# ScalarE's penalty in place of TensorE's mask product for every unit of the first FFN, one transfer for graph A's adjacency, and new orders

### Which function is being tuned?

```python
x = x + relu(concat([ln(x), (adj / rowsum(adj)) @ ln(x)]) @ W + b)          # first graph layer
e = argmax(ln(x) @ router_w.T + router_b)                                    # one of 32 experts, hidden 32
x = x + relu(relu(ln(x) @ W1[e] + b1[e]) @ W2[e] + b2[e])                    # first FFN
att = sigmoid(s1[:, None] + s2[None, :] + att_b) * adj * masks               # second graph layer
x = x + (att / rowsum(att)) @ h
x = x + sum over the best 2 of 8 experts of w_e * (gelu(xn @ W1[e] + b1[e]) @ W2[e] + b2[e])   # second FFN, hidden 256
```

### What was edited?

Units 0 to 7 get ScalarE's penalty like the rest: the mask product, its weights, the two filler products ahead of it, the first half's own one-hot choice (`first_choice`) and the bf16 identity made on VectorE go; the identity comes by a DMA. The sign is now turned once, in the rounding of the first FFN's up weights, in place of in the halves of x. Graph A's adjacency comes as one transfer of 1 MB right behind A's x, and B's x as one of 256 KB behind it. The orders of TensorE, ScalarE and VectorE change; GpSimd's in one place. In the diff, cut to its core:

```diff
@@ sync
             load_x(eng, A, 0)
             load_x(eng, A, 1)
-            load_adj(eng, A, 0)
-            load_x(eng, B, 0)
-            load_x(eng, B, 1)
-            load_adj(eng, A, 1)
+            load(eng, adj[A][:, :, :], adj_d[A], adj_in[A][0])
+            load(eng, xs[B][:, :, :], x_d[B], x_in[B][0])
             load(eng, later[:, 0:EARLY_N], later_d[:, 0:EARLY_N], early_in)
+            load(eng, ident_b, consts_d[:, 0:P], choice_in)
             load(eng, raw_0up[:, :], w0up_d, w0up_in)
@@ tensor, up_products(n)
-                if FAR_FIRST <= n and kind == "K":
-                    need("far_ok", far_ok, n - FAR_FIRST + 1)
-                elif n >= 2:
-                    eng.wait_ge(hid_ok, n - 1)
                 if kind == "K":
+
+                    need("far_ok", far_ok, n + 1)
...
-                last = three(up[n % 2][:, at], [w[:, u * P:(u + 1) * P] for w in w],
-                             [x[g][:, at] for x in (xt_h, xt_l)], kind == "F" or n < FAR_FIRST, n >= FAR_FIRST)
-                if n >= FAR_FIRST:
-                    last.then_inc(up_ps, 1)
-                elif n >= FAR_FIRST - 2:
-
-                    mm(up[n % 2][:, HALF[1]], warm[:, 0:P], warm[:, 0:HN], start=False, stop=True, skip_group_check=True)
-
-            def take_out(n):
-
-                u, at = UNITS[n][2], part_of(n)[0]
-                need("masks_ok", masks_ok, 1)
-                need("first_choice_ok", first_choice_ok, 1)
-                mm(up[n % 2][:, at], off_w[:, u, :], sel0_t[A][:, at], start=False, stop=True, skip_group_check=True
-                   ).then_inc(up_ps, 1)
+                three(up[n % 2][:, at], [w[:, u * P:(u + 1) * P] for w in w],
+                      [x[g][:, at] for x in (xt_h, xt_l)], kind == "F", True).then_inc(up_ps, 1)
@@ tensor, the order where the first FFN starts
             gather0(B, 0)
+            turn_choice0(A, 0)
             gather0(B, 1)
-            turn_first_choice()
+            up_products(0)
             turn(1, A, 1)
-            up_products(0)
-            take_out(0)
             up_products(1)
-            take_out(1)
+            score_weights()
+            down0(0)
+            up_products(2)
+            down0(1)
+            up_products(3)
+            down0(2)
             route0(A, 1)
-            up_products(2)
-            take_out(2)
-            up_products(3)
-            take_out(3)
-            down0(0)
             up_products(4)
-            take_out(4)
+            down0(3)
@@ scalar
             def far(n):
 
                 _, g, u, h = UNITS[n]
+                need("warm_ps", warm_ps, 1)
                 need("numbers_ok", numbers_ok, 1)
-                need(f"who_rep_ok{g}", who_rep_ok[g], spread_of(g, h))
-                need("hid_ok", hid_ok, n - 1)
+                need(f"who_rep_ok{g}", who_rep_ok[g], h + 1)
+                if n >= 2:
+                    need("hid_ok", hid_ok, n - 1)
...
             hi(1, A, 0)
-            up0_rounded(1)
-            first_choice0()
+            choice0(A, 0)
+            far(0)
+            far(1)
+            activate(0)
+            far(2)
+            activate(1)
+            far(3)
+            activate(2)
             whole(1, A, 1)
-            activate(0)
-            activate(1)
+            far(4)
+            activate(3)
             hi(1, A, 1)
@@ vector
             normed(1, A, 0)
+            expert_numbers()
             aggregated(A, 1)
+            best_one(A, 0)
             layer_stats(1, A, 1)
             lo(1, A, 0)
             up0_rest(0)
-            best_one(A, 0)
             normed(1, A, 1)
+            own(B)
             up0_rest(1)
-            own(B)
-            expert_numbers()
-            best_one(A, 1)
-            lo(1, A, 1)
             aggregated(B, 0)
```

More of the change, by code:

```diff
@@ L179, in spot @@
             return wide[g][:, BANK:BANK + HN] if h else tr[g][:, 0:HN]
-        ident_in, first_in, early_in, later_in, w0up_in, w0dn_in, w1up_in, w1dn_in = (
-            sem(n) for n in ("ident_in", "first_in", "early_in", "later_in", "w0up_in", "w0dn_in",
+        ident_in, first_in, early_in, later_in, choice_in, w0up_in, w0dn_in, w1up_in, w1dn_in = (
+            sem(n) for n in ("ident_in", "first_in", "early_in", "later_in", "choice_in", "w0up_in", "w0dn_in",
                              "w1up_in", "w1dn_in"))
-        x_in = [sems(f"x_in{h}") for h in range(HALVES)]
-        adj_in = [sems(f"adj_in{h}") for h in range(HALVES)]
+        x_in = [[sem(f"x_in{h}_a") for h in range(HALVES)], [sem("x_in_b")] * HALVES]
+        adj_in = [[sem("adj_in_a")] * HALVES, [sem(f"adj_in{h}_b") for h in range(HALVES)]]
         out_done = sems("out_done")
         pool_set, scores_ps, scores_ok = (sem(n) for n in ("pool_set", "scores_ps", "scores_ok"))
-        numbers_ok, masks_ok, ident_b_ok, first_choice, first_choice_ps, first_choice_ok = (
-            sem(n) for n in ("numbers_ok", "masks_ok", "ident_b_ok", "first_choice", "first_choice_ps", "first_choice_ok"))
+        warm_ps, numbers_ok = sem("warm_ps"), sem("numbers_ok")
         w0up_hi, w0up_ok, w1up_hi, w1up_ok = (sem(n) for n in ("w0up_hi", "w0up_ok", "w1up_hi", "w1up_ok"))
@@ L219, in part_of @@
             return (slice(0, N), range(NT)) if h is None else (HALF[h], range(h * HT, (h + 1) * HT))
[L221 to L228, removed]
         def waiter(eng):
@@ L333, in _ @@
             inv_std(2, A, 1)
+            inv_std(2, B, 0)
             inv_std(3, A, 0)
             inv_std(3, A, 1)
-            inv_std(2, B, 0)
             ratio(A)
@@ L356, in keep_warm @@
                 for i in range(products):
-                    mm(up[i % 2][:, :], warm[:, 0:P], warm[:, :], start=True, stop=True)
+                    last = mm(up[i % 2][:, :], warm[:, 0:P], warm[:, :], start=True, stop=True)
+                last.then_inc(warm_ps, 1)
             def turn(l, g, h):
@@ L364, in turn @@
                 if l == 0:
-                    eng.wait_ge(x_in[h][g], 16)
+                    eng.wait_ge(x_in[g][h], 16)
                 else:
@@ L426, in route0 @@
                 last.then_inc(lg0_ps[g], 1)
[L428 to L434, removed]
             def turn_choice0(g, h):
-                need("ident_b_ok", ident_b_ok, 1)
-                eng.wait_ge(who_ok[g], spread_of(g, h))
+                need("choice_in", choice_in, 16)
+                eng.wait_ge(who_ok[g], h + 1)
                 for t in range(HT):
@@ L455, in up_products @@
                 else:
+                    eng.wait_ge(hid_ok, n - 1)
                     need(f"xt_lo{g}", xt_lo[g], 2 * HALVES)
@@ L594, in _ @@
             gather0(B, 0)
+            turn_choice0(A, 0)
             gather0(B, 1)
-            turn_first_choice()
+            up_products(0)
             turn(1, A, 1)
-            up_products(0)
-            take_out(0)
             up_products(1)
-            take_out(1)
-            route0(A, 1)
-            up_products(2)
-            take_out(2)
-            up_products(3)
-            take_out(3)
-            down0(0)
+            score_weights()
[4 more added lines that the diff above has]
+            down0(2)
+            route0(A, 1)
             up_products(4)
-            take_out(4)
+            down0(3)
             up_products(5)
-            score_weights()
+            down0(4)
             turn_choice0(A, 1)
-            take_out(5)
             up_products(6)
-            take_out(6)
-            down0(1)
+            turn(1, B, 0)
+            down0(5)
             up_products(7)
-            down0(2)
-            take_out(7)
-            down0(3)
+            down0(6)
+            route0(B, 0)
             up_products(8)
-            down0(4)
-            down0(5)
+            down0(7)
             up_products(9)
-            down0(6)
+            down0(8)
             up_products(10)
-            down0(7)
-            turn(1, B, 0)
+            down0(9)
             up_products(11)
-            down0(8)
+            down0(10)
             up_products(12)
-            route0(B, 0)
-            down0(9)
+            down0(11)
             up_products(13)
-            down0(10)
-            down0(11)
+            turn(1, B, 1)
             down0(12)
             up_products(14)
+            turn(2, A, 0)
+            turn_choice0(B, 0)
             up_products(15)
-            turn_choice0(B, 0)
             down0(13)
@@ L647, in _ @@
             route0(B, 1)
-            turn(2, A, 0)
+            project1(A, 0)
             down0(16)
             up_products(18)
+            up_products(19)
             down0(17)
-            up_products(19)
+            turn_choice0(B, 1)
             turn(2, A, 1)
-            project1(A, 0)
+            down0(18)
+            up_products(20)
             project1(A, 1)
-            up_products(20)
-            turn_choice0(B, 1)
+            up_products(21)
+            down0(19)
             first_score(A)
-            down0(18)
-            down0(19)
```

(204 more changed lines are left out.)

72 lines of the change are left out of this document (17 added, 55 removed).

### What does the profiler show before the change?

The page is one execution under the profiler, slowest core; times in us unless marked ns, Lnnn a source line. Parts: engine busy times, 40 slices in busy tenths (PEclk is TensorE's granted clock), DMA queues, the critical chain, the costliest instruction groups (busy, mean ns, idle before and its releaser), DMA issues.

```text
span 121.1 us, 2493 instructions; the slowest of 8 cores (120.5 to 121.1 us)
## 1 busy us (share of the span) xinstructions
PE 114.8 (95%) x887; PEld 105.9 (87%) x887; DVE 79.5 (66%) x345; ACT 73.7 (61%) x149; POOL 19.9 (16%) x41
## 2 busy tenths in 40 slices
PE   5996899999999999999999999999999999999990
PEld 2486789999999999999989999889988999999990
DVE  0416899999986748798894592886497004858172
ACT  4470461669999999999786685357746552223500
POOL 5220242583220200024220000040020000000000
PEclk9999999999999999999999999999999999999999
DMA  3699999820000000000000000000000000002002
GB/s 118 139 247 286 334 307 313 311 122 0 5 3 0 0 0 5 0 3 0 5 0 0 0 0 5 0 0 0 0 3 3 5 0 0 0 0 88 4 0 87
DMA packets 4428, 7.25 MB, mean 60 GB/s; under 512 B 448, under 2 KB 3776, under 8 KB 4160
## 3 DMA queue, kind: packets, MB, share of 16 engines
q1 hardware_dynamic: 4128, 6.83, 18.6%
q10 hardware_dynamic: 288, 0.26, 0.6%
HBM read 6.56 MB, written 0.52 MB: 59 GB/s over the span
## 4 chain that ended last, share of the span: by engine, by line
PE 84%; DMA 7%; DVE 5%; SPq 1%; issue 1%; DVEq 0%
PE wide_a L504 12%; PE wide_b L504 10%; PE up L350 10%; PE up L352 9%; PE up L351 9%; DMA adj_a<-in_adj 7%; PE wide_a L488 6%; PE wide_b L488 6%; PE wide_b L408 3%; PE wide_a L548 3%; PE wide_b L548 3%; DVE xs_b L1238 2%; PE wide_a L408 2%; PE wide_a L531 1%; PE up L472 1%; PE tr_a L370 1%
## 5 line engine op out<-in xcount | busy, mean ns | idle before, releaser
L853 ACT ACTIVATE hid<-up,later 128x256 f32<-128x256 f32 (+1 forms) x64 | 36.7, 579 | 22.5 <-PE up L352 20.6
L1238 DVE SCALAR_TENSOR_TENSOR xs_b<-wide_b,wsel_b,xs_b 128x128 f32<-128x128 f32 x30 | 8.5, 345 | 13.7 <-PE wide_b L504 13.7
L504 PEld LDWEIGHTS wide_a<-raw_dn,hid 128*128 128x128 f32 x128 | 16.1, 191 | 0.9
L504 PE MATMUL wide_a<-raw_dn,hid 128*128 128x128 f32 x128 | 16.4, 275 | 0.0
L504 PEld LDWEIGHTS wide_b<-raw_dn,hid 128*128 128x128 f32 x120 | 14.2, 192 | 0.4
L504 PE MATMUL wide_b<-raw_dn,hid 128*128 128x128 f32 x120 | 14.4, 275 | 0.0
L296 POOL TENSOR_TENSOR rstd_a<-var_a,half 128x2 f32<-128x2 f32 x8 | 5.7, 715 | 28.2 <-DVE var_a L1041 28.2
L296 POOL TENSOR_TENSOR rstd_b<-var_b,half 128x2 f32<-128x2 f32 x8 | 5.8, 721 | 27.7 <-DVE var_b L1041 27.7
L488 PE MATMUL wide_b<-raw_0dn,hid 128*128 128x128 f32 x64 | 9.3, 276 | 0.0
L488 PE MATMUL wide_a<-raw_0dn,hid 128*128 128x128 f32 x64 | 9.2, 278 | 0.0
L1238 DVE SCALAR_TENSOR_TENSOR xs_a<-wide_a,wsel_a,xs_a 128x128 f32<-128x128 f32 x32 | 9.0, 344 | 0.1
(11 more groups left out here) (255 smaller groups left out, 255.6 us busy)
## 6 DMA issues: line engine op xcount, KB each, us to landing
adj_a<-in_adj SPq DMA_DIRECT2D x2, 512.0 KB, 8.9
adj_b<-in_adj SPq DMA_DIRECT2D x2, 512.0 KB, 10.9
raw_up<-in_w1up SPq DMA_DIRECT2D x1, 1024.0 KB, 13.6
raw_dn<-in_w1dn SPq DMA_DIRECT2D x1, 1024.0 KB, 15.3
raw_0up<-in_w0up SPq DMA_DIRECT2D x1, 512.0 KB, 10.3
raw_0dn<-in_w0dn SPq DMA_DIRECT2D x1, 512.0 KB, 11.6
later<-in_later SPq DMA_DIRECT2D x1, 471.0 KB, 11.3
first<-in_first ACTq DMA_DIRECT2D x2, 128.0 KB, 3.6
```

Source lines behind the costliest of these rows:

```text
L504: return mm(summed_in(g, u // PER_E1, t), hid[:, n % HELD, at], raw_dn[:, u * D:(u + 1) * D], start=start, stop=stop, skip_group_check=True)
L853: act(hid[:, n % HELD, at], up[n % 2][:, at], func, bias=col(bias, u, u + 1), scale=sign).then_inc(hid_ok, 1)
L1238: last = v.scalar_tensor_tensor(xs[g][:, t], summed_in(g, e, t), wsel[g][:, t, e:e + 1], xs[g][:, t], ALU.mult, ALU.add)
```

### What were the times without the change?

| | |
|---|---|
| median of 3 runs | 123.16 us (122.68 to 125.13) |
| the profiled execution | 122.9 us, span 121.1 us on the slowest core (others from 120.5) |
| TensorE busy | 114.8 us, 95% of the span |
| ScalarE busy | 73.7 us, 61% |
| VectorE busy | 79.5 us, 66% |
| granted TensorE clock | 1.0 (2.4 GHz), 0.998 on one core |
| idle waits of TensorE that the view of waits names | 1.4 us for adj_a, 1.3 at the start, 0.5 for xt_b, 0.2 for xn_a |

### Did it help?

Change in run time: +1.1%.

The changed kernel takes 124.32 us (median of 4 runs, 124.3 to 124.43) against 123.16 us (122.68 to 125.13) before: ratio 1.0109, 95% interval 1.008 to 1.0138, so 1.1% slower. The execution at 125.13 us was a slow one, and the ratio compares the means of the fast ones, 124.34 and 123.00 us, 1.34 us apart. The span of the slowest core grew from 121.1 to 122.5 us, of all cores by about as much.

What follows compares the result with a forecast made beforehand. TensorE was taken to bound the kernel, ScalarE close behind: 123.16 - 1.2 (products) + 1.2 (ScalarE) + 0.7 (choice wait) - 0.4 (adjacency) = 123.5 us, range 121.2 to 125.6 us.

Steps and rivals of the forecast that it cites:

- Twelve hundredths of a us for each product that goes, 1.2 us for ten: TensorE's stream: eight mask products and two fillers cost 0.12 us each, all on the path, so removing them saves 1.2 us.
- ScalarE's eight new penalties would pace the first FFN and cost 1.2 us: First FFN: eight penalties of 0.479 us on ScalarE make it the pacing engine, costing 1.2 us.
- The sum of its idle time: ScalarE, where the change acts: idle 2.75 of 22.6 us against 3.8 us of penalties; about 1.1 us does not fit.
- The wait at the first choice: Between B's two gathers: TensorE waits 0.7 us, as VectorE must first finish the expert numbers, 0.95 us of small operations.
- The adjacency in one piece: Start: one transfer, x of B no longer ahead of its second half, saves 0.4 us of a 1.4 us wait.
- later orders: Changed engine orders after the start, counted as costing nothing.

### Why was the prediction right on the outcome and wrong on several of its steps?

The main cause of the measured outcome, 1.1% slower (124.32 us against 123.16): the new fixed orders opened waits of TensorE in three places, which together outweigh the mask products that it no longer runs. In a part of the kernel that TensorE, VectorE and ScalarE nearly fill at once, moved operations made VectorE or ScalarE late. Below, "stream" is the time from graph B's first gather (adjacency by features) to TensorE's last product, as the median of the cores: 100.36 us before, 101.22 after.

| place | worth | shown by |
|---|---|---|
| mask products and fillers gone | -0.77 us net | the kernel before without them: 122.36 us, stream 99.59 us and not 100.36 |
| start: ScalarE copies x before it makes `centre` | +0.48 us on the median core | with the centring put back first: gather at 9.96 us and not 10.42 |
| first choice of experts and second half's norm of graph A | +0.61 us | waits of 0.42 and 0.19 us in the trace of the changed kernel; both went when, in a kernel without the early penalties, VectorE's expert numbers were moved behind them |
| graph A's last norm, 53 to 58 us | +0.70 us | without its statistics and without ScalarE's penalties for units 24 to 31: stream 100.52 us and not 101.22 |

Their sum is +1.02 us. The measured loss is 1.34 us on the median core (0.48 us at the start and 0.86 in the stream), and as much between the means of the times that the ratio of 1.0109 compares (123.00 and 124.34 us), so 0.3 us has no place in the table. Nor are the rows fully apart: the -0.77 us already holds a wait of 0.24 us for the same second norm. An estimate from the starts of all products says where the rest of the stream goes: the distances beyond the usual ones add up to 1.6 us more than before, 0.5 us of it in the first 8 us behind B's first gather and 1.0 us in the four around A's last norm; the remainder is spread and stays open. The last row's penalties and statistics stood in the kernel before too, so the run shows what holds the stage and not that each piece is new. That the stage held less before is seen in the trace: there the turn of A's first half started 0.12 us behind the product ahead of it, after the change 0.45 us.

- **Twelve hundredths of a us for each product that goes, 1.2 us for ten, was right for a product by itself, wrong for what all ten save.** Two units with their products took 1.05 us, without them 0.82 us. But with all ten gone the kernel before gained 0.6 us (0.77 us in the stream): VectorE, which had just kept up, became late twice. The step missed that a saving on the leading engine is worth only as much as the next engine is ahead.
- **That ScalarE's eight new penalties would pace the first FFN and cost 1.2 us was wrong.** The sum of its idle time, 2.75 us against 3.8 us of new work, was a bound over a stretch whose end could move other work behind it. With those penalties left out of the changed kernel it took 124.58 us, no faster than 124.32. ScalarE does help to hold a stage, but a later one, 53 to 57 us, where units run at 0.90 us each and where the penalties are old ones.
- **The wait at the first choice, put at 0.7 us, was nearly right**: 0.42 us for the choice, 0.61 us with the norm behind it. Its reason was right too, VectorE's expert numbers ahead of both. Moved later they only shifted it: a kernel without the early penalties and with the numbers late waited 1.2 us for the second half's choice and took 125.3 us, against 124.58 us with them early.
- **The adjacency in one piece, put at 0.4 us gained, brought nothing that could be measured, and its reason was wrong.** The gain was to come from x of B no longer standing ahead of the second half. But the wait of 1.4 us was for the first half, which the old order sent first; no wait for the second half is in the trace. The first half landed at 9.67 us on the median core before, the whole at 10.00 us after. Nor was the 1.4 us to be had in full: the core that showed it had come to the gather early, as its first transposition started at 5.77 us and those of the others at 6.30 to 6.84. With the centring first, six of eight cores waited for the one transfer, and with the old transfers in its place the kernel took 124.06 us against 124.16, intervals overlapping.
- **Not counted was the start order (+0.48 us), and later orders were put at nothing where they cost up to 0.70 us.** The swap of two ScalarE operations near the start was not priced. Two errors of the sum, 1.2 us too much for ScalarE and about 1.2 us too little for orders, cancelled by luck; the two savings that came short, 0.4 us each for the mask products and the adjacency, are about what the forecast of 123.5 us missed.

The rule to judge by was the waits. Matmul busy time was 95% of the span before and after. The Trainium skill says, in "Perfetto Trace Analysis", section "Identifying the Most-Contended Engine", that this share is not a good measure of how close a kernel is to its limit, because pipelined matmuls look smaller in the trace. What this case shows fits it: 10 products fewer and over 1 us more left the share where it was.

### What carries over to other kernels?

When three engines are each busy for most of a stage (here TensorE for 3.9, VectorE for 3.6 and ScalarE for 4.0 of 4.1 us), price a change by the waits that it opens, not by the work that it takes from the busiest one; ten products of 0.12 us each were worth 0.77 us and not 1.2, because VectorE was not far enough ahead. Look at every swapped pair in an order near the start of a serial chain, however small the operations. And if relieving one engine gains almost nothing, relieve the second with it before dropping the stage: here 0.2 us for VectorE alone became 0.7 us with ScalarE relieved too.

### What did the runs show of the hardware?

The filler products at the start change their pace at a different time on each core. On the slowest core of the kernel before, TensorE's weight loads:

```profile
3.85 0.15 PEld L357 LDWEIGHTS up<-warm 128*128 128x128 bf16 x1 [0.28 <-issue]
4.28 0.15 PEld L357 LDWEIGHTS up<-warm 128*128 128x128 bf16 x1 [0.28 <-issue]
4.69 0.75 PEld L357 LDWEIGHTS up<-warm 128*128 128x128 bf16 x4 [0.26 <-issue]
```

They come every 0.43 us up to 4.69 us and then four in 0.75 us, while the granted clock reads 1.00 for the whole stretch. On five of the eight cores all thirteen fillers keep the 0.43 us. The first transposition behind them starts at 5.77 to 6.84 us in the kernel before and at 5.48 to 6.84 us in the changed one; the earlier a core's pace changes, the earlier it starts. The Trainium skill gives, in "TensorE: Matmul & The Clock Gate", section "Wait — 56ns, not 53.3ns?", 426.7 ns from start to start for 512 columns while the array is cold and 215.7 ns once warm; the trace's 0.43 us agrees with the first, and the 0.22 us between the last four with the second. So the pace shows a change that the granted clock's rows do not. The earliest core of the kernel before gains nothing, as it then waits 1.4 us for the adjacency.

The landing of the first transfers differs between cores of one execution: with the centring first, the one transfer of graph A's adjacency, issued at 1.65 us on every core, landed between 9.60 and 10.66 us, and the first gather started between 9.73 and 10.80 us. That is nearly as large as the whole effect of the change, and the metric takes the last core.
